# A graph network kernel: the attention sums run one group later, the one-hot rows load in two pieces, and register loads are not checked

### Which lines change?

Five edits. (1) In the attention pass, group 3 of a batch is summed and added in the slot after the next, between the first steps of that slot; on PE and on DVE each group's sums move one place later, and two batches are left over at the end of a layer instead of one. (2) SP loads `oh` in two pieces, tiles 0 to 11 and tiles 12 to 15, each when its part of the buffer is free; `ohT` is issued first. (3) In `shifts` four operations that do not lead to the split move behind it, one copy goes, and one operation on 4 columns is new. (4) `windows` takes a part of a batch, and loads without the runtime check; a slot calls it twice (4 and 12 numbers). (5) ACT runs four batches of one-hots with every three pays. The slot loop becomes 2 slots, 7 rounds of 6, and 8 more.

```diff
         def batches(eng, body):
-            body(0, 0, 0)
-            with eng.Fori(0, (NB - 1) // 6) as i:
-                for m in range(1, 7):
+            for b in range(2):
+                body(b, b, 0)
+            with eng.Fori(0, (NB - RING - 2) // 6) as i:
+                for m in range(2, 8):
                     body(i * 6 + m, m, i)
...
                 def batch_loads(b, m, i):
                     u = m % 2
-                    if m >= 2:
-                        sp.wait_ge(summed1, (l * NB + b - 1) * BODY)
-                        settle(sp)
-                    sp.dma_start(oh[:, u, :, :].rearrange("p t e -> p (t e)"), oh_d[bass.ds(b * P, P), :]
-                                 ).then_inc(oh_ld[u], 16)
+                    n3 = BODY - TG
...
+                    if m >= 2:
+                        sp.wait_ge(summed1, (l * NB + b - 2) * BODY + n3)
+                        settle(sp)
+                    sp.dma_start(oh[:, u, 0:n3, :].rearrange("p t e -> p (t e)"), oh_d[bass.ds(b * P, P), 0:n3 * P]
+                                 ).then_inc(oh_ld[u], 16)
+                    if m >= 2:
+                        sp.wait_ge(summed1, (l * NB + b - 1) * BODY)
+                        settle(sp)
+                    sp.dma_start(oh[:, u, n3:BODY, :].rearrange("p t e -> p (t e)"),
+                                 oh_d[bass.ds(b * P, P), n3 * P:BODY * P]).then_inc(oh_ld3[u], 16)
...
                 _, at = nc.values_load_multi_w_load_instructions(
-                    wreg[which][0:1, bass.ds(b * BODY, BODY)], engines=[mybir.EngineType.DVE],
-                    min_val=0, max_val=NW - 1)
+                    wreg[which][0:1, bass.ds(b * BODY + lo, n)], engines=[mybir.EngineType.DVE],
+                    min_val=0, max_val=NW - 1, skip_runtime_bounds_check_because=
+                    "each is the count of NW comparisons less one, the first of which always holds")
...
-                    c.link(dve, v.tensor_copy(mx[:, :, 0], fw[:, :, BODY]))
-                    c.link(dve, v.scalar_tensor_tensor(lg[:, :, 0], fw[:, :, 0], kpen[:, bass.ds(b * BODY, 1)],
-                                                       vv[:, 0, 0:H], ALU.add, ALU.add))
...
-                    c.link(dve, v.scalar_tensor_tensor(flat(lg), flat(lg), 0.2, flat(lg), ALU.mult, ALU.max))
-                    c.link(dve, v.tensor_tensor(fdif[:, :], lg[:, :, 0], lg[:, :, 1], ALU.subtract))
-                    c.link(dve, v.tensor_copy(vv[:, :, H:2 * H].rearrange("p t h -> p h t"), lg[:, :, 1:BODY + 1]))
+                    c.link(dve, v.scalar_tensor_tensor(vv[:, :, H:2 * H].rearrange("p t h -> p h t"),
+                                                       lg[:, :, 1:BODY + 1], 0.2, lg[:, :, 1:BODY + 1],
+                                                       ALU.mult, ALU.max))
...
                     v.tensor_copy(vp[:, :, 2, :], vr[:, :, :]).then_inc(e1d.sem, 1)
+                    c.link(dve, v.tensor_copy(mx[:, :, 0], fw[:, :, BODY]))
+                    c.link(dve, v.scalar_tensor_tensor(lg[:, :, 0], fw[:, :, 0], kpen[:, bass.ds(b * BODY, 1)],
+                                                       er[:, bass.ds(b * BODY, 1), :].rearrange("p t h -> p (t h)"),
+                                                       ALU.add, ALU.add))
+                    c.link(dve, v.scalar_tensor_tensor(lg[:, :, 0], lg[:, :, 0], 0.2, lg[:, :, 0], ALU.mult, ALU.max))
+                    c.link(dve, v.tensor_tensor(fdif[:, :], lg[:, :, 0], vv[:, 0, H:2 * H], ALU.subtract))
...
                     if m > 0:
-                        pb, pm_, ps = b - 1, m - 1, (m - 1) % RING
-                        at = windows(1, pb)
                         values(pb, pm_, ps, 0)
+                    if m > 1:
+                        late = windows(1, b - 2, BODY - TG, TG)
+                    segments(b)
+                    if m > 1:
+                        add(b - 2, 3, late)
+                    if m > 0:
+                        at = windows(1, pb, 0, BODY - TG)
                         rescale(pb, at)
...
+                    ends(b)
                     if m > 0:
                         values(pb, pm_, ps, 1)
-                        add(pb, 0, at)
-                    ends(b)
+                        add(pb, 0, at[0:TG])
+                    shifts(b)
                     if m > 0:
                         values(pb, pm_, ps, 2)
-                        add(pb, 1, at)
-                    shifts(b)
+                        add(pb, 1, at[TG:2 * TG])
+                    logits(b, s)
                     if m > 0:
                         values(pb, pm_, ps, 3)
-                        add(pb, 2, at)
-                    logits(b, s)
-                    if m > 0:
-                        add(pb, 3, at)
+                        add(pb, 2, at[2 * TG:3 * TG])
...
-            with act.Fori(0, PAIRS // 2) as i:
-                for u in range(2):
-                    pay(1, 0, field0, pay0f, i * 2 + u)
-                    one_hots_turned(i * 2 + u, u)
-            pay(1, 0, field0, pay0f, PAIRS - 1)
-            for b in range(PAIRS - 1, NB):
-                one_hots_turned(b, b % 2)
+            with act.Fori(0, NB // 4) as i:
+                for u in range(4):
+                    if u < 3:
+                        pay(1, 0, field0, pay0f, i * 3 + u)
+                    one_hots_turned(i * 4 + u, u % 2)
+            with act.Fori(NB // 4 * 3, PAIRS) as k:
+                pay(1, 0, field0, pay0f, k)
```

More of the change, by code:

```diff
@@ L385, in build @@
         oh_ld = [sem(f"oh_ld{u}") for u in range(2)]
+        oh_ld3 = [sem(f"oh_ld3{u}") for u in range(2)]
         ohT_ld = [sem(f"ohT_ld{u}") for u in range(2)]
@@ L449, in batches @@
         def batches(eng, body):
-            body(0, 0, 0)
-            with eng.Fori(0, (NB - 1) // 6) as i:
-                for m in range(1, 7):
+            for b in range(2):
+                body(b, b, 0)
+            with eng.Fori(0, (NB - RING - 2) // 6) as i:
+                for m in range(2, 8):
                     body(i * 6 + m, m, i)
-            for b in range((NB - 1) // 6 * 6 + 1, NB):
+            for b in range((NB - RING - 2) // 6 * 6 + 2, NB):
                 body(b, b, 0)
@@ L1120, in clear_sums, with windows @@
                 link(v.memset(sums[:, :, :], 0.0))
-            def windows(which, b):
+            def windows(which, b, lo=0, n=BODY):
                 _, at = nc.values_load_multi_w_load_instructions(
-                    wreg[which][0:1, bass.ds(b * BODY, BODY)], engines=[mybir.EngineType.DVE],
-                    min_val=0, max_val=NW - 1)
+                    wreg[which][0:1, bass.ds(b * BODY + lo, n)], engines=[mybir.EngineType.DVE],
+                    min_val=0, max_val=NW - 1, skip_runtime_bounds_check_because=
+                    "each is the count of NW comparisons less one, the first of which always holds")
                 return at
@@ L1251, in add @@
                         dve.wait_ge(added1, n + TG)
-                        cell = sums1[:, bass.ds(at[TG * g + t], 1), :].rearrange("p w f -> p (w f)")
+                        cell = sums1[:, bass.ds(at[t], 1), :].rearrange("p w f -> p (w f)")
                         v.tensor_tensor(cell, cell, bank[(0, 1, 6, 7)[t]][:, 0:KT], ALU.add).then_inc(added1, 1)
@@ L1314, in slot @@
                     c.begin(rnd)
+                    pb, pm_, ps = b - 1, m - 1, (m - 1) % RING
                     if m > 0:
-                        pb, pm_, ps = b - 1, m - 1, (m - 1) % RING
-                        at = windows(1, pb)
                         values(pb, pm_, ps, 0)
+                    if m > 1:
[5 more added lines that the diff above has]
+                        at = windows(1, pb, 0, BODY - TG)
                         rescale(pb, at)
@@ L1321, in slot @@
                         c.link(dve, v.memset(fexp[:, :], 1.0))
-                    segments(b)
+                    ends(b)
                     if m > 0:
                         values(pb, pm_, ps, 1)
-                        add(pb, 0, at)
-                    ends(b)
+                        add(pb, 0, at[0:TG])
+                    shifts(b)
                     if m > 0:
                         values(pb, pm_, ps, 2)
-                        add(pb, 1, at)
-                    shifts(b)
+                        add(pb, 1, at[TG:2 * TG])
+                    logits(b, s)
                     if m > 0:
                         values(pb, pm_, ps, 3)
-                        add(pb, 2, at)
-                    logits(b, s)
-                    if m > 0:
-                        add(pb, 3, at)
+                        add(pb, 2, at[2 * TG:3 * TG])
                     c.end()
@@ L1340, in _ @@
                 last = NB - 1
+                late = windows(1, last - 1, BODY - TG, TG)
+                add(last - 1, 3, late)
                 at = windows(1, last)
@@ L1348, in _ @@
                 for g in range(GROUPS):
-                    add(last, g, at)
```

(14 more changed lines are left out.)

### What did one profiled run look like?

How to read it: one execution, slowest core, us unless ns; L and a number is a source line. 1 busy time by engine, 2 the same in 40 slices (tenths; PEclk the granted TensorE clock), 3 DMA queues, 4 the chain that set the end, 5 groups by cost and what they waited for, 6 DMA issues and landing times.

```text
span 14792.3 us, 175648 instructions
## 1 busy us (share of the span) xinstructions
PE 7211.3 (49%) x31719; PEld 5535.1 (37%) x31719; DVE 6728.6 (45%) x21354; ACT 1440.4 (10%) x4017; POOL 7944.1 (54%) x8233
## 2 busy tenths in 40 slices
PE   0001555666566666666667566644443443443443
PEld 0001555555334444344443444423333333333332
DVE  7721555444355554455553555533334334334334
ACT  0010111222210002200003000030001000000000
POOL 0777776665035552155530555507754774774774
PEclk9999666777687667877778777765555555555555
DMA  2000333223374443844436544422222223223224
GB/s 100 1 24 25 126 126 112 71 71 68 140 273 132 129 131 80 340 132 131 131 106 267 177 131 131 131 75 53 53 55 91 53 53 89 52 53 89 52 53 106
DMA packets 652848, 1557.48 MB, mean 105 GB/s; under 512 B 298394, under 2 KB 334942, under 8 KB 602824
## 3 DMA queue, kind: packets, MB, share of 16 engines
q0 software_dynamic: 303392, 635.15, 17.2%
q1 hardware_dynamic: 334184, 837.75, 15.6%
q10 hardware_dynamic: 14976, 81.80, 1.4%
HBM read 1000.52 MB, written 556.74 MB: 105 GB/s over the span
## 4 chain that ended last, share of the span: by engine, by line
PE 22%; issue 19%; DVE 17%; POOL 14%; DMA 13%; DVEq 11%; ACT 3%; SPq 0%; POOLq 0%; ACTq 0%
DVEq L1124 10%; POOL rec_d L816 8%; PE psum L1867 7%; POOL arena L822 6%; DMA tab_d<-arena 4%; PE psum L1889 4%; DMA arena<-chtab_d,srcr 4%; PE psum L1773 4%; DVE arena L1134 3%; PE psum L1693 3%; DVE arena L1253 3%; DMA arena<-h_d,srcr 1%; PE psum L1687 1%; DVE arena L1244 1%; DMA rec_d<-arena 1%
## 5 line engine op out<-in xcount | busy, mean ns | idle before, releaser
L822 POOL DMA_INDIRECT arena<-tab_d,idxr x2496 | 2439.3, 977 | 3534.9 <-SPq L670 1666.9
L1773 PE MATMUL psum<-arena 128*128 128x129 f32 x8320 | 2053.9, 423 | 2510.9 <-DMA arena<-chtab_d,srcr 1656.1
L822 POOL DMA_INDIRECT arena<-chtab_d,srcr x2496 | 2357.0, 944 | 1275.0 <-issue 1188.4
L1773 PEld LDWEIGHTS psum<-arena 128*128 128x128 f32 x8320 | 1761.5, 312 | 2788.3 <-issue 2099.8
L1867 PE MATMUL psum<-arena 128*128 128x260 f32 x4992 | 1933.8, 553 | 1294.3 <-DVE arena L1244 1240.0
L816 POOL DMA_INDIRECT rec_d<-arena x1568 | 1570.1, 1001 | 879.0 <-issue 502.1
L1867 PEld LDWEIGHTS psum<-arena 128*128 128x128 f32 x4992 | 1326.2, 280 | 1639.3 <-issue 1271.1
L1134 DVE TENSOR_TENSOR arena<-arena,psum 128x129 f32 x4160 | 1202.9, 289 | 1458.8 <-PE psum L1773 1011.1
L1393 DVE TENSOR_SCALAR arena<-iota,low 128x128 f32<-128x128 f32 x3328 | 771.4, 307 | 1225.3 <-issue 1225.2
L1253 DVE TENSOR_TENSOR arena<-arena,psum 128x260 f32 x2496 | 1059.2, 424 | 481.7 <-PE psum L1867 271.6
L822 POOL DMA_INDIRECT arena<-h_d,srcr x832 | 785.3, 944 | 573.9 <-issue 546.2
(11 more groups left out here) (281 smaller groups left out, 8007.2 us busy)
## 6 DMA issues: line engine op xcount, KB each, us to landing
tab_d<-arena SPq DMA_DIRECT2D x156, 2080.0 KB, 8.1
arena<-oh_d SPq DMA_DIRECT2D x156, 1024.0 KB, 5.5
arena<-ohT_d SPq DMA_DIRECT2D x156, 512.0 KB, 6.7
oh_d<-arena ACTq DMA_DIRECT2D x52, 1024.0 KB
arena<-tab_d,idxr POOLq DMA_INDIRECT x2496
arena<-chtab_d,srcr POOLq DMA_INDIRECT x2496
arena<-rec_d SPq DMA_DIRECT2D x212, 132.0 KB, 2.2
ohT_d<-arena ACTq DMA_DIRECT2D x52, 512.0 KB, 5.0
```

The source lines that it names most:

```text
L822: nc.gpsimd.indirect_dma_start(out=dst, out_offset=None, in_=table, in_offset=bass.IndirectOffsetOnAxis(ap=at, axis=0)).then_inc(done, 16)
L1773: mm(bank[2 + t][:, 0:width], onehot[:, g, t, :], src[:, t, 0:width], start=True, stop=True).then_inc(summed, 1)
```

### How fast was the old version?

| | us |
|---|---|
| runs shown, median (lowest to highest of 3) | 14793.68 (14791.87 to 14797.13) |
| the profiled execution: device time | 14794.21 |
| its span, first to last instruction | 14792.3 |
| PE busy, mean granted clock | 7211.3 (49%), 0.675 |
| DVE busy | 6728.6 (45%) |
| POOL busy | 7944.1 (54%) |
| ACT busy | 1440.4 (10%) |

### What was predicted before the run?

DVE's order was taken to bound the attention slot, with PE and POOL following. Attention -1021, L0 -142, sort +18 and plain passes 0 sum to -1145, from 14,794 to 13,650 us, range 13,400 to 13,960.

### Faster or slower?

The kernel now needs 8.2% less time.

The changed kernel took 13,575.85 us (median of 4 runs, 13,572.26 to 13,579.04) against 14,794.14 for the one before: a ratio of 0.9176, 95% interval 0.916 to 0.9192, or 1218 us less. The prediction was 13,650 in a range of 13,400 to 13,960, from a sum of -1145.

| stage | before | after | difference | forecast |
|---|---|---|---|---|
| scatters of the sort's half | 1047.6 | 1060.2 | +12.6 | +18 |
| gathers of L0 | 1190.6 | 1045.7 | -144.9 | -142 |
| attention, three layers | 4301.9 | 3217.7 | -1084.2 | -1021 |
| plain passes (each) | 1038.6 to 1039.0 | 1038.9 to 1039.6 | 0 | 0 |

A forecast was written before the change was run, and what follows sets the result against it.

The forecast's parts named there:

- Checks: Register-load checks on DVE: 4.40 us leave each attention slot and each L0 batch.
- plain passes: 208 calls lose 4.40 us each on DVE, but POOL's issue hides it: 0 gain.
- L0 and the one-hots: POOL takes over L0's gathers, -142 us; four batches of one-hots per three pays cost the sort +18.
- The attention slot: DVE's slot falls from 27.25 to 20.7 us; with seven jumps 1100 us a layer, -1021 for three layers.
- The second load: A slot on DVE now loads registers twice; the extra load costs 0.6 us.
- The late bank waits: DVE's adds lose 1.74 us a slot of waiting for PE's sums, with 0.4 given back.
- the wait for a map at the higher clock: DVE's wait for PE's map before the shifts falls from 2.86 to 1.4 us a slot.
- rival (a): POOL's gathers set every attention slot at 20.0 us and its lead swallows the jumps: 13,408 us; chance 0.08.
- Rival (b): PE's map falls to the lower clock in every slot, 3.3 us over its mean: 14,154 us; chance 0.10.
- Rival (c): Only the asserts go; 16 register operations on DVE stay, 2.9 of the 4.40 us: 14,141 us; chance 0.02.
- Rival (d): DVE's SBUF-only operations delay POOL's gather descriptors, POOL 26.4 us a slot: 14,520 us; chance 0.03.
- Rival (e): Piece 2 of oh lands late for map's 13th tile, some 10 us a slot: 15,209 us; chance 0.02.

The follow-up runs named there:

- before_unchecked: The kernel before with the unchecked register loads alone: 14,042.52 us, ratio 0.9494.
- after_old_pay: The changed kernel with one batch of one-hots per pay, as before the change: 13,591.7 us.
- after_checked: The changed kernel with the runtime checks of the register loads put back: 14,702.96 us, ratio 0.9936.
- the filled gap: The changed kernel with checks put back and seventeen unused identity products on PE ahead of its wait for mend, before map: 14,382.89 us.
- after_one_piece: The changed kernel with oh loaded in one 1024 KB transfer after all sums of the batch two before: 14,135.1 us.
- after_unrolled: The changed kernel with all 52 slots of a layer written out on DVE, ACT and PE, without jumps back: 13,538.38 us.

### Why was the prediction right, and where its steps were off?

*Checks.* 4.40 us a call on DVE's path held where they could be seen alone: L0 -116.5 against -117, and 3.9 to 4.3 a slot in before_unchecked. Behind POOL in the plain passes they were worth nothing, as said.

*L0 and the one-hots.* -144.9 for -142 and +12.6 for +18. after_old_pay shows both halves of edit 5: 13 us given in the sort for 24 at L0's start.

*The attention slot.* The layers fell by 1084 us where the sum had 1021, and the step that was off is the last line of the slot's sum: 20.7 on DVE plus seven jumps of 6.36 in full, 44.5 us a layer. DVE's slot is 19.4 where nothing disturbs it. The second load was priced at 0.6 on top of the first, of which 5.34 - 4.40 = 0.94 stood open before; both together now cost 0.73. The late bank waits are 24.1 / 156 = 0.15 for 0.4, and the wait for a map at the higher clock is 1.20 for 1.4 (2.42 on average, with the maps behind jumps). So 18.25 - 0.94 + 0.73 + 0.15 + 1.20 = 19.4. A layer has six jumps and not seven (behind the last round the loop falls through; the kernel before has seven and not the eight of the prediction, which makes its slot 27.37 for 27.25), and each took 3.1 to 4.6 us, not 6.36, with up to 3.1 more for map.

POOL's pace is 20.5 a slot, not 20.0, and its lead of three buffers covers most of a jump: it waited 33.8 us in the first layer, and 59 times 0.3 of that is the gap that stands between any two gathers. So the mechanism was that of rival (a), POOL, with a floor that (a) had too low: 832 x 1.283 = 1067 us of a layer are POOL's, and the jumps add some 14 to 19, where the forecast had 1100 and (a) 1040. That the forecast came within 75 us is in part luck: DVE's slot was 1.3 too long, and POOL's floor, half a microsecond over its price, stood close under it. The floor could be read before; the page of the kernel before has 977 ns for a gather of this table, where the prediction took the plain pass's pace and the 0.95 of one gather, beside one of 1.40:

```profile
L822 POOL DMA_INDIRECT arena<-tab_d,idxr x2496 | 2439.3, 977 | 3534.9 <-SPq L670 1666.9
```

What makes some of these gathers long is open.

*Rival (b)* came at the right price and in the wrong place. Behind a jump map takes 6.8 instead of 3.7, 3.1 us for my 3.3, and that in 15 of 18 cases; 61 other maps lost the higher clock for part of their time. after_checked shows (b) in full. The prediction treated edits 1 and 4 as terms that add. They don't: unchecked loads alone bring 754, the others alone 94, both 1218, and of the 370 over their sum some 320 are PE's clock, as the filled gap shows.
The Trainium skill, "TensorE: Matmul & The Clock Gate", section "HAM oscillation — how this bites in real kernels", describes PE falling back to its lower clock at each recurring wait and starting every stretch slow. The traces agree: 2.90 us of standing ahead of a map at 0.50, 0.84 ahead of one at 1.00.

*Rival (c)* is out: the register operations went with the asserts. (Its -94 for L0 does not follow from its terms, 52 x 1.47 = 76, or 101 with the 25 us of the start; nothing else rests on it.) *Rival (d)* is out: gathers take 978 ns on average where they took 977 before, though DVE's work has closed up. *Rival (e)* decided nothing: the second piece lands 4.4 us after its issue, and PE waited for it 24.4 us in the whole run, nearly all of it in one slot near each layer's end, where it landed 12 to 15 us after its issue. Around that issue in the first layer the DMA engines were 0.91 to 1.01 busy at only 91 and 80 GB/s (5190 to 5196, 5202 to 5208), nearly all of it by gathers; why was not tried.

### What carries over to other kernels?

Look at what stands ahead of PE in each slot, not only at what the slot's bound engine loses: here 2.9 to 3.0 us of standing went with a burst of products nearly twice as long, so two edits that each take a part of such a wait away can be worth more together than alone. When one engine's chain is shortened by a quarter, price the next engine from its own rows in that stage (its slowest issues included), and ask how much lead it has before counting a stall in full. And a check on a register's value is work on the engine's sequencer that no busy share shows.

### What was not expected of the hardware?

A register load of 4 numbers took 0.34 us, of 12 numbers 0.85 and of 16 numbers 1.10, about 0.06 us a number. The Trainium skill, "DMA: Bandwidth & Descriptors", section "Latency and other measured facts", gives 600 ns as the least; the short load here is below it, and the measurement decides. A jump back of DVE's loop took 6.1 to 7.4 us, from the branch to the sequencer's next instruction, in the kernel before and in before_unchecked, 3.1 to 5.5 in the changed kernel and in after_checked, and 2.8 to 3.3 in after_one_piece: it follows neither the checks nor the number of instructions in the loop. The traces show what goes on meanwhile. The DMA queue that the profile calls "instruction", in a jump of the kernel before (4635.5 to 4642) and in one of the changed kernel (4694.6 to 4698): packets, MB, share.

```profile
q14 instruction: 2, 0.02, 1.2%
...
q14 instruction: 1, 0.01, 0.6%
```

It moves two packets of 8 KB in each of the 21 jumps of the kernel before and of before_unchecked, one in each of the 18 of the changed kernel, of after_checked and of after_one_piece, and none where a loop ends and falls through; the next instruction starts 1.1 to 1.7 us behind the end of the last packet. So the stall goes with a load of instructions. Why the two loops differ in packets stays open, and no run here changes that alone; after_unrolled takes all these jumps out.
